# Two expert tiles of a gated cross-attention and mixture-of-experts kernel, worked on in the drain of the attention stage

## Chip, cores, metric

One core of one Trainium2 chip. The metric is the device time of one execution in microseconds; lower is better.

## The reference, cut to what matters

```python
x = x + tanh(g_xattn) * attention(layernorm(x), ctx, ctx, mask)    # 16 heads of 16, x is 8 x 512 x 256
x_flat = layernorm(x).reshape(-1, 256)
probs = softmax(x_flat @ router_w + router_b)                      # 8 experts
top_w, top_idx = top_k(probs, 2)
for e in range(8):
    h = gelu(x_flat @ expert_up[e].T)                              # 256 -> 1024
    output = output + comb[:, e:e + 1] * (h @ expert_down[e].T)    # 1024 -> 256
x = x + tanh(g_ffn) * output
```

The reference computes every expert for every row; comb is zero except for a row's two experts, so the kernel routes each of the 4,096 rows to two experts only. All of it is float32.

## The kernel before

**Stages.** First come eight rounds of attention, one for each batch of 512 rows: a prologue, seven passes of `few_body` (the first two written out, five in a loop) and `few_last`. (A second, general form of these rounds, `batches`, is chosen by a flag when the mask leaves too many keys; it does not run here.) Round b computes batch b's attention, and, for the batch before, the output projection with its residual (`few_residual`), the normalisation (`few_stats2`, `newton`, `few_normalise2`), the router's logits and the choice of two experts (`choose`). `rank` counts on TensorE how many rows stand ahead of each row in its expert, `place` turns that into a row number of the DRAM buffer `routed` (one region per expert, with the number of rows placed so far kept in `Rb`), and GpSimd scatters the normalised rows there (`scatter`, eight indirect DMAs for a batch, two batches behind the attention). `few_last` is the drain: it finishes the last two batches (`w` and `w_end` in its code), one after the other.

**The experts.** When all rows lie in `routed`, the last count of `Rb` gives the number of tiles of 256 rows for each expert, at least one (`tiles_i`: eight numbers of tiles, and eight sums of the tiles ahead). The main loop goes over the experts' tiles; the ones here are numbered 0 to 35. For a tile, TensorE multiplies in three passes of high and low parts, in four parts of the hidden dimension: `up(0)`, `up(1)`, `up(2)`, `down(0)`, `up(3)`, `down(1)`, then it transposes the rows of the next tile, then `down(2)`, `down(3)`: 48 matmuls up, 48 down, 4 transposes. ScalarE applies Gelu twice to each part (a rounded and a full copy), VectorE subtracts for the low part (`h_lo`); after the transposes ScalarE and VectorE make the high and low part of the next rows (`high_x`, `low_x`). VectorE scales the result by the gate into `ye`, and GpSimd adds it to `out` with two indirect DMAs (`added`). SyncE reads a tile's rows one tile ahead into `xe` (once `xt_full` says that the rows before were transposed), and, when the tile before has been added, its gates and row numbers into `meta`.

**Weights.** They come through one raw buffer (`up_raw`, `dn_raw`) and are split into high and low parts in two sets of tiles by parity. In an expert's first tile (`split`) ScalarE copies the next expert's four parts, one behind each pair of Gelus, and VectorE subtracts. Then ScalarE itself issues the load of the expert after that:

```python
tile(base_, nxt)
if load:
    act.wait_ge(s["w_lo"], 4 * e + 8)
    load_w(e + 2)
```

The first expert's weights are loaded by SyncE in `few_last`, copied there by ScalarE and subtracted by VectorE in `low_first`, two parts behind each of the last two `place`; the second expert's are loaded when these are done (`w_lo`).

**Orders.** Each engine's program is written out by hand. Which of the eight PSUM banks an item of a round uses is given by the tables `FEW_START`, `FEW_ROUND`, `FEW_LAST`, and `take` waits until the bank's last item has been read. In a round `few_shifted(w, 0)` waits for the maxima (`MS`) first and then issues twelve score matmuls and four with the maxima. GpSimd writes, behind the last scatter, 256 empty rows at the end of each expert's region (`pads`, sixteen indirect DMAs, `pads0_in`, `pads1_in`, `pads_in`), then adds tile results. SyncE waits for `pads_in` before it enters the second expert.

## Time and profile before

| | us |
|---|---|
| median of 3 runs (732.95 to 733.95) | 733.31 |
| the profiled execution's own time | 730.88 |
| its span, first to last instruction | 729.1 |
| TensorE busy in the span | 642.7 (88%) |
| VectorE busy | 409.4 (56%) |
| ScalarE busy | 350.8 (48%) |
| GpSimd busy | 225.6 (31%) |

Times inside the kernel count from the span's start. In the profile PE is TensorE's matmuls, PEld its weight loads, DVE is VectorE, ACT ScalarE, POOL GpSimd and SP SyncE; a q behind the name is the engine's sequencer. All matmuls of the kernel stand under one line of a helper (L795), the transposes of rounds under L857. "idle before" is the time in which the engine did nothing ahead of a group, with what released it; "issue" means that the profile shows nothing that it waited for.

### The profile page before, as it was taken

The numbers are of one execution on the slowest core, as the hardware profiler recorded it, in microseconds if no ns is written. First come the engines' busy times: TensorE is split into PE (matmuls) and PEld (weight loads), VectorE is DVE, ScalarE is ACT, GpSimd is POOL, SyncE is SP. The second block draws the span as 40 slices with busy tenths as digits, with TensorE's granted clock in tenths as the row PEclk, the third lists the DMA queues.
The fourth block names the chain that finished last, engine by engine and source line by source line (L and its number), as shares of the span: only waits on it lengthen the run. The fifth ranks groups of instructions, "written<-read, shape, count | busy, mean of one in ns | idle before, by whom it ended". The sixth has DMA issues, their size and how long they took to land.

```text
span 729.1 us, 15415 instructions
## 1 busy us (share of the span) xinstructions
PE 642.7 (88%) x5118; PEld 582.0 (80%) x5119; DVE 409.4 (56%) x1015; ACT 350.8 (48%) x626; POOL 225.6 (31%) x178
## 2 busy tenths in 40 slices
PE   2788998999999630999999999999999999999993
PEld 2556666667667420899999999999999999999993
DVE  5756988988989673536336353354363453333331
ACT  4345556556556520545446454364453454344440
POOL 2400141441443445742231313232232313132231
PEclk9999999999999855899999999999999999999997
DMA  7311323423527316464432635235344323232321
GB/s 243 92 27 35 105 75 101 161 69 103 163 66 246 117 47 222 122 167 111 101 52 43 163 55 150 51 44 160 45 122 84 52 50 44 45 44 46 45 52 22
DMA packets 74651, 68.23 MB, mean 94 GB/s; under 512 B 27648, under 2 KB 69120, under 8 KB 74624
## 3 DMA queue, kind: packets, MB, share of 16 engines
q1 hardware_dynamic: 52176, 33.99, 16.5%
q0 software_dynamic: 14576, 21.36, 15.4%
q10 hardware_dynamic: 7872, 12.58, 5.2%
q8 instruction: 10, 0.16, 0.1%
q14 instruction: 17, 0.14, 0.1%
HBM read 39.87 MB, written 25.02 MB: 89 GB/s over the span
## 4 chain that ended last, share of the span: by engine, by line
PE 71%; DVE 16%; issue 5%; ACT 3%; DMA 2%; POOL 1%; DVEq 1%; POOLq 0%; SPq 0%; ACTq 0%
PE ps L795 66%; PE ps L857 2%; PE ps L1255 2%; DVE st L1286 2%; DVE MX L1611 2%; DMA raw<-in_mask 1%; DVE lg L1470 1%; ACT xn L515 1%; POOL routed L1885 1%; DMA routed<-pay,slot_i 1%; DVE x L1648 1%; DVE nw L1307 1%; DVE nw L1305 1%; DVE nw L1303 1%; ACT prob L656 1%
## 5 line engine op out<-in xcount | busy, mean ns | idle before, releaser
L795 PE MATMUL ps<-dn_r,hr_r 128*128 128x256 f32 x1728 | 222.5, 281 | 0.0
L795 PE MATMUL ps<-xet_r,up_r 128*128 128x256 f32 x1728 | 214.1, 281 | 3.1 <-DVE xet_r L1798 1.6
L795 PEld LDWEIGHTS ps<-xet_r,up_r 128*128 128x128 f32 x1728 | 206.6, 190 | 4.9 <-issue 4.9
L795 PEld LDWEIGHTS ps<-dn_r,hr_r 128*128 128x128 f32 x1728 | 209.5, 188 | 0.0
L1972 POOL DMA_INDIRECT out_rows<-ye,meta x72 | 113.9, 1582 | 296.3 <-DVE ye L1820 276.0
L1810 DVE TENSOR_TENSOR hr_r<-hf,hr_r 128x512 fp32r<-128x512 f32 x144 | 99.6, 691 | 154.4 <-ACT hf L768 154.2
L767 ACT ACTIVATE hr_r<-ps 128x512 fp32r<-128x512 f32 x144 | 86.5, 601 | 191.2 <-PE ps L795 190.9
L768 ACT ACTIVATE hf<-ps 128x512 f32<-128x512 f32 x144 | 86.1, 598 | 0.0
L1885 POOL DMA_INDIRECT routed<-pay,slot_i x56 | 54.9, 980 | 64.5 <-DVEq L1519 49.6
L1820 DVE TENSOR_SCALAR ye<-ps,meta 128x256 f32<-128x256 f32 x72 | 31.5, 480 | 59.4 <-PE ps L795 48.7
L795 PE MATMUL ps<-KD_r,qb_r 128*128 128x512 f32 x192 | 51.6, 407 | 1.5 <-issue 1.5
L1877 POOL TENSOR_TENSOR xres<-xres,gbo_b 128x1024 f32<-128x1024 f32 x7 | 17.5, 2504 | 98.0 <-DMA xres<-in_x 97.7
L795 PEld LDWEIGHTS ps<-KD_r,qb_r 128*128 128x128 f32 x192 | 33.9, 189 | 14.6 <-issue 7.0
L750 ACT ACTIVATE xet_r<-ps 128x512 fp32r<-128x512 f32 x37 | 22.5, 609 | 45.6 <-PE ps L1210 24.2
L1798 DVE TENSOR_TENSOR xet_r<-ps,xet_r 128x512 fp32r<-128x512 f32 x37 | 25.5, 690 | 31.5 <-ACT xet_r L750 31.5
L1611 DVE TENSOR_REDUCE MX<-ps 128x8 f32<-128x512 f32 x64 | 40.4, 678 | 1.2 <-PE ps L795 1.0
L795 PEld LDWEIGHTS ps<-wo_r,OT_r 128*128 128x128 f32 x192 | 26.8, 213 | 11.8 <-DVE OT_r L1639 3.8
L656 ACT ACTIVATE prob<-ps 128x512 f32<-128x512 f32 x64 | 32.2, 628 | 6.5 <-PE ps L795 6.5
L795 PE MATMUL ps<-wo_r,OT_r 128*128 128x256 f32 x192 | 29.6, 311 | 6.0 <-DVE OT_r L1639 3.4
L795 PEld LDWEIGHTS ps<-xt_r,wq_r 128*128 128x128 f32 x96 | 18.9, 204 | 11.6 <-DVE x L1648 4.2
L795 PE MATMUL ps<-xt_r,wq_r 128*128 128x512 f32 x96 | 26.1, 426 | 1.5 <-DVE xt_r L1392 1.5
L795 PE MATMUL ps<-qb_r,KD_r 32*128 32x512 f32 x192 | 20.2, 533 | 7.3 <-ACT MS_r L661 6.3
(176 smaller groups left out, 661.1 us busy)
## 6 DMA issues: line engine op xcount, KB each, us to landing
xe<-routed SPq DMA_DIRECT2D x37, 265.0 KB
up_raw<-in_up ACTq DMA_DIRECT2D x6, 1024.0 KB, 6.0
dn_raw<-in_down ACTq DMA_DIRECT2D x6, 1024.0 KB, 8.8
xin<-in_x SPq DMA_DIRECT2D x10, 512.0 KB, 3.5
out_rows<-x SPq DMA_DIRECT2D x8, 512.0 KB, 6.1
xres<-in_x SPq DMA_DIRECT2D x7, 512.0 KB, 5.5
ctv_r<-ct_r SPq DMA_DIRECT2D x16, 128.0 KB
up_raw<-in_up SPq DMA_DIRECT2D x2, 1024.0 KB, 7.7
```

Source lines behind the costliest of these rows:

```text
L656: nc.scalar.activation(prob[:, m, p, :], ps[:, w.bank(item), :], ACT.Exp, scale=SCALE).then_inc(free[w.bank(item)], 1)
L750: nc.scalar.activation(xet[:, 0, :, :], ps[:, 5, :].rearrange("p (k n) -> p k n", k=2), ACT.Copy).then_inc(s["xt_hi"], 1)
L767: nc.scalar.activation(hr[:, 0, p, :], bank, ACT.Gelu)
L768: nc.scalar.activation(hf[:, p, :], bank, ACT.Gelu).then_inc(s["act_f"], 1)
L795: return pe.matmul(o, a, b_, start=start, stop=stop, skip_group_check=True)
L1611: v.tensor_reduce(MX[:, q, :].rearrange("p (g r) -> p g r", r=32)[:, :, 2 * m:2 * m + 2], bank.rearrange("p (g x n) -> p g x n", g=4, x=2) ...
L1798: v.tensor_tensor(xet[:, 1, :, :], ps[:, 5, :].rearrange("p (k n) -> p k n", k=2), xet[:, 0, :, :].bitcast(F32), ALU.subtract).then_inc(s[ ...
L1810: v.tensor_tensor(hr[:, 1, p, :], hf[:, p, :], hr[:, 0, p, :].bitcast(F32), ALU.subtract).then_inc(s["h_lo"], 1)
L1820: ins = v.tensor_scalar(ye[:, half, :], ps[:, 3 + half, 0:D], meta[:, half, bass.ds(e + 1, 1)], None, ALU.mult)
L1877: ins = g_.tensor_tensor(x_[:, :, :], x_[:, :, :], gbo[:, :].unsqueeze(1).to_broadcast([P, QT, D]), ALU.add)
L1885: pool.indirect_dma_start(routed, bass.IndirectOffsetOnAxis(ap=slot_i[:, slots, j, q:q + 1], axis=0), src[:, q, :], None).then_inc(s["scat ...
L1972: pool.indirect_dma_start(out, bass.IndirectOffsetOnAxis(ap=meta[:, half, 0:1].bitcast(I32), axis=0), ye[:, half, :], None, compute_op=ALU ...
```

## The change

**What it does.** The first two tiles (`EARLY = 2`) of expert 0 are worked on inside `few_last`. Their 512 rows are read into `xe_early` by `gather_early` once the scatters of the first five batches (`HELD`) have landed. The rank of batch 5, the sixth, also returns the number of rows placed so far; `place` compares it with 256 and 512 (`whole`, 0 or 1 for each tile), and `early_gate` is the gate times `whole`. So a tile that is not filled by the first five batches adds zero, and is done again in the main loop: expert 0's number of tiles is lowered by the number of whole ones, at least one, and its rows start behind them (`done`, `skipped`). The main loop's tile numbers start at 2.

**The memory.** The first expert's weights, the early rows and results, `hr` and `hf` get places that no attention tensor in use then covers. So the first weights are loaded in the prologue (`few_prologue`, `load_w(0)`) and rounded by ScalarE in the first two rounds (`high_first`). VectorE's `low_first` is spread over the drain. The second expert's load follows as before when `w_lo` reaches 4, and its copies move into early tile 1.

**The orders.** TensorE transposes the early rows before the last projections, does `up(0)` and `up(1)` behind the logits of batch 6, transposes batch 7 and takes its logits ahead of and behind the rank of batch 6, and does the rest of tile 0 and all of tile 1 behind the last rank. ScalarE, VectorE and GpSimd follow: GpSimd adds tile 0 (`add_early(0)`), writes the pads of experts 1 and 0, adds tile 1, and only then writes the pads of experts 2 to 7. Expert 0 and 1 are written out ahead of the loop on ScalarE and VectorE, expert 0 without a split of weights. In every round `few_shifted(w, 0)` now waits for the maxima behind its twelve score matmuls, and the second output projection has a bank of its own (3 for 1).

```diff
+EARLY = 2
...
-             + [(("proj", 0), 1), (("xt", 0), 0), (("rank",), 2), (("xt", 1), 5), (("proj", 1), 1), (("num", 0), 7), (("den",), 6),
+             + [(("proj", 0), 1), (("xt", 0), 0), (("rank",), 2), (("xt", 1), 5), (("proj", 1), 3), (("num", 0), 7), (("den",), 6),
...
-               (0, ("x2t", 0), 0), (0, ("x2t", 1), 1), (0, ("logits",), 5), (0, ("rank",), 6),
-               (1, ("x2t", 0), 7), (1, ("x2t", 1), 3), (1, ("logits",), 0), (1, ("rank",), 1)])
+               (0, ("x2t", 0), 0), (0, ("x2t", 1), 1), (0, ("logits",), 3),
+               (1, ("x2t", 0), 2), (1, ("x2t", 1), 0), (0, ("rank",), 1), (1, ("logits",), 3), (1, ("rank",), 1)])
...
+        xe_early = sbe("xe_early", [P, 2 * EARLY, ROW])
+        sbe("under_early", [P, 2 * 2 * KD * D - 2 * EARLY * ROW])
+        xet = sbe("xet_r", [P, 2, KD, TILE], F32R)
+        ye_early = sbe("ye_early", [P, 2 * EARLY, D])
+        hr = sbe("hr_r", [P, 2, 4, 2 * TILE], F32R)
...
+        EARLY_UP = [6, 7, 6, 7]
...
                 few_context(0)
                 load_x(2, 2)
+                load_w(0)
...
-                sp.wait_ge(s["x_in"], 16 * (B + 2))
-                load_w(0)
+                gather_early(w)
...
+            def gather_early(w):
+
+                last_q = ("q", 1)
+                sp.wait_ge(free[w.prev.bank(last_q)], w.prev.before(last_q) + 1)
+                sp.wait_ge(s["first_rows"], 16 * (EARLY + 1))
+                sp.wait_ge(s["scattered"], 16 * 8 * HELD + 16)
+                sp.dma_start(xe_early[:, :, :], routed[0:EARLY * TILE, :].rearrange("(h p) r -> p h r", p=P)).then_inc(s["x_dma"], 16)
+                sp.wait_ge(s["x_dma"], 16)
+                sp.sem_inc(s["x_dma"], 16 * (EARLY - 1))
+
...
+            sp.wait_ge(s["x_dma"], 16 * EARLY)
+            sp.sem_inc(s["meta_dma"], 16 * EARLY)
+            done = sp.value_load(tiles_i[0:1, 2 * E:2 * E + 1], min_val=0, max_val=EARLY)
+            sp.dma_start(xe[:, :, :], routed[bass.ds(within(done * TILE), TILE), :].rearrange("(h p) r -> p h r", p=P)).then_inc(s["x_dma"], 16)
...
+                if isinstance(b, int):
+                    high_first(range(2 * b, 2 * b + 2))
...
+            def high_first(parts):
+                act.wait_ge(s["w_dma"], 32)
+                for j in parts:
+                    nc.scalar.activation(w_part(0, 0, j), w_raw(j), ACT.Copy).then_inc(s["w_first"], 1)
...
+                high_x(0)
                 copy_x2t(w)
-                act.wait_ge(s["w_dma"], 32)
-                for j in range(4):
-                    nc.scalar.activation(w_part(0, 0, j), w_raw(j), ACT.Copy).then_inc(s["w_first"], 1)
...
+                for p in range(4):
+                    gelus(0, p, EARLY_UP[p])
+                high_x(1)
+                tile(1, 0, 0, True)
...
-            with act.Fori(0, E // 2 - 1) as k:
+            expert(0, 0, False, True)
+            expert(1, 1, True, True)
...
+                if held:
+                    pe.wait_ge(s["slots_done"], n)
+                    mm(o[:, QT * E:QT * E + E], onesb[:, :], Rb[:, :], True, True)
...
-                if m == 0:
-                    is_read(w.prev, ("max",))
...
+                if m == 0:
+                    is_read(w.prev, ("max",))
...
-                rank(w, B - 3, ("rank", B - 3))
+                rank(w, B - 3, ("rank", B - 3), True)
                 turn_den(w)
                 spread(w, B - 1, 0)
                 spread(w, B - 1, 1)
+                is_read(w, ("num", 1))
+                transpose_x(0)
                 projs(w_end, B - 1)
                 turn_x2(w, B - 2, pay_last)
                 logits(w)
+                pe.wait_ge(s["xt_lo"], 2)
+                pe.wait_ge(s["w_lo"], 2)
+                for item in (("den_t",), ("inv", 0)):
+                    is_read(w, item)
+                for p in range(2):
+                    up(0, 0, p, EARLY_UP[p])
+                turn_x2(w_end, B - 1)
                 rank(w, B - 2)
-                turn_x2(w_end, B - 1)
                 logits(w_end)
                 rank(w_end, B - 1)
-
-            both(pe, lambda: rounds(pe, few_prologue, few_body, few_last), lambda: batches(pe, prologue, body, tail))
...
+                for p in range(2, 4):
+                    up(0, 0, p, EARLY_UP[p])
+                count_rows()
+                pe.wait_ge(s["w_lo"], 4)
+                down(0, 0, 0, DOWN)
+                down(0, 0, 1, DOWN)
+                transpose_x(1)
+                down(0, 0, 2, DOWN)
+                down(0, 0, 3, DOWN)
+                tile(1, 0)
...
+                c(v.tensor_tensor(whole[:, EARLY:EARLY + 1], whole[:, 0:1], whole[:, 1:2], ALU.add))
+                dve.wait_ge(s["x_dma"], 16)
+                for n in range(EARLY):
+                    c(v.tensor_scalar(early_gate[:, n, :], xe_early[:, 2 * n:2 * n + 2, D + 1], whole[:, n:n + 1], None, ALU.mult))
+                low_x(0)
+                low_first(range(1))
                 dve.wait_ge(s["xn2_done"], B - 1)
-                for i in range(2):
-                    few_residual(w_end, B - 1, i, xn)
+                few_residual(w_end, B - 1, 0, xn)
+                low_first(range(1, 2))
+                few_residual(w_end, B - 1, 1, xn)
                 few_stats2(c, w_end)
                 newton(c, slice(1, 2), s["scaled"])
                 choose(c, w, B - 2, pay_last)
                 place(c, w, ("rank",), 1)
-                low_first(range(2))
+                low_first(range(2, 4))
                 choose(c, w_end, B - 1)
                 place(c, w_end)
-                low_first(range(2, 4))
-
...
+                for p in range(4):
+                    low_h(0, p)
+                count_tiles()
+                low_x(1)
+                early_y(0, DOWN)
+                for p in range(4):
+                    low_h(1, p)
+                    low_part(0, 0, p)
+                low_x(2)
+                early_y(1, DOWN)
 
...
+            def early_y(T, halves):
+                dve.wait_ge(s["down_done"], 4 * T + 8)
+                for half in range(2):
+                    ins = v.tensor_scalar(ye_early[:, 2 * T + half, :], halves[half], early_gate[:, T, half:half + 1], None, ALU.mult)
+                ins.then_inc(s["y_done"], 1)
...
+                c(v.tensor_tensor(tf[:, 0:1], tf[:, 0:1], whole[0:1, EARLY:EARLY + 1], ALU.subtract))
+                c.wait()
+                c(v.tensor_scalar(tf[:, 0:E], tf[:, 0:E], 1.0, None, ALU.max))
...
-            with dve.Fori(0, E // 2 - 1) as k:
+            expert(0, 0, False)
+            expert(1, 1, True)
+            with dve.Fori(1, E // 2 - 1) as k:
...
+                for n in range(1, EARLY + 1):
+                    pool.dma_start(routed[n * TILE:(n + 1) * TILE, :].rearrange("(h p) r -> p h r", p=P), pay_last[:, 0:2, :]).then_inc(s["first_rows"], 16)
+                    pool.wait_ge(s["first_rows"], 16 * n + 16)
...
+            def add_early(T):
+
+                pool.wait_ge(s["y_done"], T + 2)
+                pool.wait_ge(s["added"], 32 * T + 16)
+                for half in range(2):
+                    rows = xe_early[:, 2 * T + half, D:D + 1].bitcast(I32)
+                    pool.indirect_dma_start(out, bass.IndirectOffsetOnAxis(ap=rows, axis=0), ye_early[:, 2 * T + half, :], None,
+                                            compute_op=ALU.add).then_inc(s["added"], 16)
...
+                pool.wait_ge(s["x1_stored"], 16 * B + 16)
+                add_early(0)
+                pad((1, 0))
+                add_early(1)
```

**Where it moves instructions.** On TensorE, in `few_last`, from the logits of batch 6 (`rw,x2t`) on; `Cb` and `Rb` are the operands of a rank. Before:

```order
L795 MATMUL ps<-rw,x2t 128x8 x8
L795 MATMUL ps<-Cb,trib 128x32
L795 MATMUL ps<-Cb,onesb 128x24
L795 MATMUL ps<-Cb,onesb 128x16
L795 MATMUL ps<-Cb,onesb 128x8
L795 MATMUL ps<-Rb,onesb 128x32
L857 MATMUL ps<-fixed,pay 128x128 x8
L795 MATMUL ps<-rw,x2t 128x8 x8
L795 MATMUL ps<-Cb,trib 128x32
```

After:

```order
L834 MATMUL ps<-rw,x2t 128x8 x8
L834 MATMUL ps<-xet_r,up_r 128x256 x24
L896 MATMUL ps<-fixed,pay 128x128 x8
L834 MATMUL ps<-Cb,trib 128x32
L834 MATMUL ps<-Cb,onesb 128x24
L834 MATMUL ps<-Cb,onesb 128x16
L834 MATMUL ps<-Cb,onesb 128x8
L834 MATMUL ps<-Rb,onesb 128x32
L834 MATMUL ps<-rw,x2t 128x8 x8
L834 MATMUL ps<-Cb,trib 128x32
L834 MATMUL ps<-Cb,onesb 128x24
L834 MATMUL ps<-Cb,onesb 128x16
```

Twenty-four up matmuls come in behind the first logits, and the eight transposes of batch 7 (`fixed,pay`) stand ahead of the rank and not behind it. The end of the short branch on TensorE, after the change:

```order
L834 MATMUL ps<-xet_r,up_r 128x256 x24
L834 MATMUL ps<-Rb,onesb 128x8
L834 MATMUL ps<-dn_r,hr_r 128x256 x24
L1274 MATMUL ps<-fixed,xe_early 128x128 x4
L834 MATMUL ps<-dn_r,hr_r 128x256 x24
L834 MATMUL ps<-xet_r,up_r 128x256 x36
L834 MATMUL ps<-dn_r,hr_r 128x256 x12
L834 MATMUL ps<-xet_r,up_r 128x256 x12
L834 MATMUL ps<-dn_r,hr_r 128x256 x12
L1274 MATMUL ps<-fixed,xe 128x128 x4
L834 MATMUL ps<-dn_r,hr_r 128x256 x24
L303 UNCONDITIONAL_BRANCH
```

Ahead of the branch's end, where the last rank stood before, there are now the rest of tile 0 and tile 1, the latter with the transposes of `xe`, the third tile's rows. On ScalarE, the end of the loop's first tile and the load of the weights behind it. Before:

```order
L764 REGISTER_ALU
L767 ACTIVATE hr_r<-ps 128x512
L768 ACTIVATE hf<-ps 128x512
L773 ACTIVATE dn_r<-dn_raw 128x1024
L767 ACTIVATE hr_r<-ps 128x512
L768 ACTIVATE hf<-ps 128x512
L773 ACTIVATE dn_r<-dn_raw 128x1024
L749 REGISTER_ALU
L750 ACTIVATE xet_r<-ps 128x512
L778 REGISTER_ALU
L755 ISA
L755 DMA up_raw<-in_up 128x2x1024
```

After, in the same place:

```order
L788 ACTIVATE hr_r<-ps 128x512
L789 ACTIVATE hf<-ps 128x512
L786 REGISTER_ALU
L788 ACTIVATE hr_r<-ps 128x512
L789 ACTIVATE hf<-ps 128x512
L786 REGISTER_ALU
L788 ACTIVATE hr_r<-ps 128x512
L789 ACTIVATE hf<-ps 128x512
L782 REGISTER_ALU
L783 ACTIVATE xet_r<-ps 128x512
L807 DMA up_raw<-in_up 128x2x1024
L808 DMA dn_raw<-in_down 128x8x256
```

The copies of weights (`up_r<-up_raw`, `dn_r<-dn_raw`) are gone from this tile, and the load (`DMA`) stands behind its `high_x` as before. The tile is now number 2, and the next one is expert 1's first.

## Rows read from the trace of the kernel before

**Rows 1.** Engines by stretch, last idle stretch of the drain: busy us (operations), granted clock, DMA

```profile
277.00:294.40 17.40, 1.12 (x5) 0.75 (x5) 3.42 (x19) 0.60 (x1) 10.35 (x11) 0.50 0.68 222
```

**Rows 2.** TensorE in order of time: start, us, operation, idle before and its releaser

```profile
261.28 0.21 PE L795 MATMUL ps<-Cb,trib 128*128 128x32 bf16 x1 [6.24 <-DVEq L1498]
...
272.22 0.21 PE L795 MATMUL ps<-Cb,trib 128*128 128x32 bf16 x1 [4.55 <-DVEq L1498]
...
276.36 0.19 PE L795 MATMUL ps<-Rb,onesb 128*128 128x8 bf16 x1 [3.83 <-issue]
291.73 1.08 PE L1210 MATMUL ps<-fixed,xe 128*128 128x128 f32 x4 [15.18 <-DMA xe<-routed]
294.37 5.94 PE L795 MATMUL ps<-xet_r,up_r 128*128 128x256 f32 x36 [1.56 <-DVE xet_r L1798]
...
307.60 4.26 PE L795 MATMUL ps<-xet_r,up_r 128*128 128x256 f32 x36
...
315.89 0.60 PE L1255 MATMUL ps<-fixed,xe 128*128 128x128 f32 x4
...
319.16 4.25 PE L795 MATMUL ps<-xet_r,up_r 128*128 128x256 f32 x36
...
330.92 4.36 PE L795 MATMUL ps<-xet_r,up_r 128*128 128x256 f32 x36
...
342.59 4.40 PE L795 MATMUL ps<-xet_r,up_r 128*128 128x256 f32 x36
```

**Rows 3.** VectorE in order of time, the drain and the first tile

```profile
250.09 0.69 DVE L1648 TENSOR_TENSOR x<-ps,xn 128x512 f32<-128x512 f32 x1 [3.12 <-PE ps L795]
...
263.13 2.36 DVE L1743 TENSOR_TENSOR up_r<-up_raw,up_r 128x1024 fp32r<-128x1024 f32 x2
267.71 0.19 DVE L1465 TENSOR_TENSOR lg<-ps,rb 128x32 f32<-128x32 f32 x1 [2.21 <-PE ps L795]
...
273.97 0.17 DVE L1517 CAST slot_i<-l 128x8 int32<-128x8 f32 x1
...
306.33 0.68 DVE L1798 TENSOR_TENSOR xet_r<-ps,xet_r 128x512 fp32r<-128x512 f32 x1
```

**Rows 4.** ScalarE in order of time, the first tile

```profile
298.30 1.06 ACT L773 ACTIVATE up_r<-up_raw 128x1024 fp32r<-128x1024 f32 x1
...
307.13 0.42 ACTq L756 DMA_DIRECT2D dn_raw<-in_down  x1
```

**Rows 5.** GpSimd in order of time: last scatter, first and last padding, first addition

```profile
284.32 0.97 POOL L1885 DMA_INDIRECT routed<-pay,slot_i  x1 [0.30 <-issue]
...
294.45 0.97 POOL L1960 DMA_INDIRECT routed<-pads,pad_i  x1 [0.30 <-issue]
...
311.39 0.97 POOL L1960 DMA_INDIRECT routed<-pads,pad_i  x1 [0.30 <-issue]
312.66 1.62 POOL L1972 DMA_INDIRECT out_rows<-ye,meta  x1 [0.30 <-issue]
```

**Rows 6.** SyncE in order of time: the read of the first tile's rows

```profile
289.08 0.37 SPq L477 DMA_DIRECT2D xe<-routed  x1
```

**Rows 7.** DMA issues, 300 to 325 us: KB each, median us from issue to landing

```profile
dn_raw<-in_down ACTq DMA_DIRECT2D x1, 1024.0 KB, 11.8
...
routed<-pads,pad_i POOLq DMA_INDIRECT x8, 6.4
```

**Rows 8.** DMA issues, 335 to 365 us

```profile
dn_raw<-in_down ACTq DMA_DIRECT2D x1, 1024.0 KB, 7.8
```

**Rows 9.** TensorE's waits, 91.9 to 229 us: us in total, times, longest

```profile
PE ps L795 <- ACT MS_r L661: 4.2, 4, 1.1
```

**Rows 10.** VectorE's waits, 91.9 to 229 us

```profile
DVE x L1648 <- PE ps L795: 1.6, 3, 0.5
...
DVE x L1648 <- issue: 0.8, 2, 0.6
```

**Rows 11.** TensorE in order of time, the second round

```profile
65.08 1.21 PE L795 MATMUL ps<-qb_r,KD_r 32*128 32x512 f32 x12 [0.69 <-ACT MS_r L661]
```

300 lines of the change are left out of this document (168 added, 132 removed).

## The prediction

> **What bounds the kernel now.** I read the stages first, then TensorE's timeline, then who waits for whom. From 294.4 us to the end TensorE runs the expert tiles back to back: tile 1 starts at 307.60, tile 2 at 319.16, tile 3 (a new expert) at 330.92, tile 4 at 342.59 [rows 2]. So a tile costs 11.56 us, 11.76 with a change of expert, and the end moves by exactly what tile 4 moves by, if nothing waits later. Ahead of that lies the drain: from 277.0 to 294.4 us TensorE is busy 1.1 us at a granted clock of 0.50 [rows 1], and there are holes of 6.24 us before 261.28, of 4.55 us before 272.22 and of 15.18 us before 291.73, the last one until the rows of the first tile are read back [rows 2]. Two tiles of work (23.1 us) fit into holes of that size, if their inputs are there.
>
> **Does the early work count?** The reference's own router on its own inputs sends 563 rows of the first five batches to expert 0, over the 512 that two whole tiles need, and the experts' tiles are 3, 5, 3, 5, 4, 5, 6 and 5, the 36 that the trace shows. So both early tiles are valid, and the main loop has 34, of which expert 0 has one.
>
> **The drain.** The first weights are loaded and rounded in the first rounds, where ScalarE has room and SyncE has nothing to do; I cost that at nothing (without that cover: four copies of 1.06 us, the length in [rows 4]). Of the weights' low parts, two of 1.2 us go into VectorE's 3.12 us hole before 250.09, and the two others stand where two stood [rows 3]. I expect the first residual on time and the rest 0.5 us late. The small additions there (one matmul of eight columns, five VectorE operations on a few columns, each about as long as the 0.19 us of one of a choice's [rows 3]) lie in the same hole or in these 0.5 us. The read of 512 rows for the early tiles is issued when batch 4's scatters have landed, in the last full round; behind it on SyncE stand only the last two stores, behind its landing on GpSimd the scatters of batch 5, which come a batch later: nothing. The two writes of zero rows go out in GpSimd's idle first round: nothing. Up-projections 0 and 1 of tile 0 fill the 6.24 us hole. The transposes and logits of the last batch come ahead of the wait for the ranks, so that the last choice starts when VectorE has done its low parts: 263.13 + 0.5 + 2.36 = 266.0, not 267.71 [rows 3]. The last ranks then come at 270.5, not 272.22. Up 2 and 3 are 24 matmuls. 36 of them take 4.26 us, but 5.94 us after the long hole [rows 2], where the granted clock is at its half level (1.2 GHz) at first; by the difference some 14 of them ran at half. So 14 slow and 10 fast ones are 4.5 us, to 275.0 or a little later. Tile 0's 48 down matmuls and 4 transposes end at 281.5; tile 1 may start 0.5 us later (VectorE counts the tiles in between), and reaches the transposes of tile 2 after 8.29 us (307.60 to 315.89 [rows 2]) at 290.3.
>
> Those transposes need tile 2's rows, read once all scatters have landed. GpSimd issues the last sixteen scatters without a hole up to 285.3, the last at 284.32 [rows 5], and SyncE reads at 289.08 [rows 6]. The count being ready 1.7 us earlier is worth only some 0.4 us there, and reading the number of skipped tiles costs about as much: nothing, within 1 us. So tile 1 waits 1.4 us and transposes at 291.7, as tile 0 did. From there to the next tile are 3.27 us (315.89 to 319.16): 295.0.
>
> **The jump.** TensorE then leaves the branch for the main loop. No row shows this with work behind it. Lower end: 0.2 us, what a change of expert adds. Upper end: 3.83 us, the idle time before the count at 276.36, which stands behind such a jump and names no releaser [rows 2]. VectorE's last operation ahead of its signal ends at 274.14 [rows 3], so some 2.1 us of it is not the signal; I take 2.1, since this is the same jump. The Trainium skill ("Runtime: NRT & Kernel Launch", Instruction fetch mechanics) says that a taken branch out of the sequencer's window stalls until the page is fetched; that agrees with this row, and with the rule the whole 3.83 us could return. **Tile 2 starts at 297.1 instead of 319.16: 22.1 us gained so far.**
>
> **What is late next: tile 3.** Expert 0 now has one tile in the loop. Before, ScalarE issues the load of expert 2's weights at 307.13, 0.47 us ahead of tile 1's start [rows 4], and they are first copied in tile 3, more than two tiles later. Now the same load is issued 0.47 us ahead of tile 3 (297.1 + 11.76 = 308.9), which copies it at once. It took 11.8 us beside the paddings' traffic, 7.8 us without [rows 7, 8]. I take 11.8, since the paddings run beside it again: 308.4 + 11.8 = 320.2. From the first copy (298.30) to the end of the next tile's low part (307.0) are 8.7 us [rows 3, 4], so tile 4 starts at 328.9; with 7.8 at 324.9; unhindered at 320.6. Queued behind this wait on ScalarE are three pairs of Gelu, for which VectorE and TensorE's down-projections wait. The Trainium skill ("SBUF — State Buffer", The DMA setup-cost knee) fits a transfer as about 2 us plus bytes over 436 GB/s. As an estimate, the 2 MB are 6.8 us, and tile 4 would start at 323.9 by this route; the row is longer and decides.
>
> **A second wait ends at the same place.** GpSimd must now issue tile 1's additions ahead of the paddings of experts 2 to 7, and SyncE may not read tile 4's rows before these have landed. Tile 1's result is there at 295.9, its two additions take 1.92 us each (312.66 [rows 5]), to 299.7. The last of twelve paddings is issued 16.94 us after the first (294.45 to 311.39 [rows 5]): 316.6. It lands 6.4 us later [rows 7], the read takes 2.65 us (289.08 to 291.73), and 3.27 us after the transposes tile 4 starts: 328.9. At the pace of the first row (0.97 + 0.30 us each) and with the 4.8 us that the last scatter took at most (284.32 to 289.08) it would be 324.4. The two waits run side by side: 328.9, not their sum. TensorE stands still some 6 us in tile 3, and after the hole of 6.24 us its clock had fallen to half, with 1.68 us lost in the restart at 294.37; I add 1.0 (ends 0 and 1.7). **Tile 4 starts at 329.9 instead of 342.59: 12.7 us gained.** From expert 1 on every expert has three tiles or more, the load is again two tiles ahead, and I expect the old pace.
>
> **The rounds.** The first twelve score matmuls of a round no longer stand behind the copy of the maxima, for which TensorE waits 4.2 us over four rounds [rows 9]. This is worth what VectorE saves, since its chain of small operations closes the round: it waits 1.6 + 0.8 us for the output projection behind those matmuls in five rounds [rows 10]. In the two first rounds TensorE is the bound, and each gets back the 0.69 us before 65.08 [rows 11]. 2.4 + 1.4 = 3.8 us. Ends: 0, if another wait takes over; 5.6, if all of TensorE's waits for the maxima come back (4.2 + 1.4).
>
> **Sum.** 12.7 + 3.8 = 16.5 us. The profiled execution, 730.88 us, would become 714.4. The runs' median lies 2.4 us above it, at 733.31, so I forecast 716.8 us.
>
> **The rivals.**
> (a) *The next weights are not late.* If load and paddings both land before tile 3 wants them, tile 4 starts at 320.6 and the gain is 22.0 + 3.8: 707.5 us. For it: a load alone took 7.8 us. Against: tile 0 made its first copy 3.9 us after its start (294.37 to 298.30), so tile 3 wants the weights at 312.8, and even that load lands at 316.2. Chance 0.07.
> (b) *The rounds give nothing.* VectorE is behind by its own operations, and the early copies sit in ScalarE's queue ahead of two copies of numerators: 720.6 us. For it: VectorE's waits for TensorE in five rounds come to little more than 2.4 us. Chance 0.15.
> (c) *The early tiles are slow.* TensorE's granted clock is 0.50 from 277.0 to 294.4. If the new work does not raise it, tiles 0 and 1 take up to 10 us more, of which 1.4 are hidden; with the jump's upper end I price this at 5 us: 721.8 us. Chance 0.13.
> (d) *Nothing is skipped, and it is slower.* If expert 0 had under 256 rows in the first five batches (between 256 and 511 one tile would count), both early results would be multiplied by zero and all 36 tiles run again. The first real tile would start at 297.1, the second at 308.7 against 307.60: 1.1 us lost. GpSimd's queue would hold the addition of that first tile until 317.9; it would land at 325.1, the next result follow at 328, where TensorE wants to go on at 324.3: 3.7 us more. 738.1 us if the rounds give nothing, 734.3 if they do; 736.2 as the middle. The count of 563 speaks against it. Chance 0.03.
> The forecast itself has 0.62.
>
> **How the numbers follow.** The unknown ends around the forecast (load 7.8 or 11.8, jump 0.2 or 3.8, clock 0 or 1.7, rounds 0 or 5.6) give 708 to 723 when all fall one way; holding 8 in 10, with (b) and (c) inside and (a) left out, I take 709 to 724. A measurement of this kernel tells about 0.2% (1.5 us) from no change. Faster takes all of the forecast, (a), (b), (c): 0.97, from which I leave 0.02 for (c) going much further than priced. So faster 0.95, same 0.02, slower 0.03.
>
> **What would show it.** In the new profile: matmuls of the first tile between 255 and 261 us; the rows of tile 2 read near 289; TensorE idle about 1.4 us before their transposes and about 2 us behind tile 1; a hole of some 6 to 8 us inside the second tile of the loop, with ScalarE waiting for the weights and SyncE for the paddings; tile starts from there on 12 to 13 us earlier than before, plus the rounds' share; no wait of the first score matmuls for the maxima. It would be wrong if that hole is absent (nearer 707), if up 2 starts later than 271, or if the loop starts after 300.

## The result and the profile after

The changed kernel takes 724.51 us (median of 4 runs, 724.12 to 725.29), the kernel before 733.63 us on the same chip (732.95 to 734.55): a ratio of 0.9888, 95% interval 0.9868 to 0.9909. It is faster by 1.1%, some 9 us where I forecast 16.5, and the time lies just above my range of 709 to 724. Two executions of the runs below, one of g4_swap and one of the kernel before beside it, took some 2,200 us and are left out of every number.

The page of the profile after: span, busy time by engine, TensorE and its granted clock over 40 slices.

```profile
span 722.3 us, 15339 instructions
...
PE 657.5 (91%) x5119; PEld 596.3 (83%) x5120; DVE 410.0 (57%) x1024; ACT 348.4 (48%) x625; POOL 224.3 (31%) x180
...
PE   2788998999999669789999999999999999999993
...
PEclk9999999999999779899999999999999999999997
```

TensorE in order of time (start, us, operation, idle before and its releaser), the drain and the first tiles, the places of [rows 2]:

```profile
253.57 4.62 PE L834 MATMUL ps<-xet_r,up_r 128*128 128x256 f32 x24
...
268.18 0.21 PE L834 MATMUL ps<-Cb,trib 128*128 128x32 bf16 x1 [6.41 <-DVEq L1561]
...
268.33 5.47 PE L834 MATMUL ps<-xet_r,up_r 128*128 128x256 f32 x24
273.60 0.23 PE L834 MATMUL ps<-Rb,onesb 128*128 128x8 bf16 x1
...
280.20 4.53 PE L834 MATMUL ps<-xet_r,up_r 128*128 128x256 f32 x36
...
289.11 0.66 PE L1274 MATMUL ps<-fixed,xe 128*128 128x128 f32 x4 [0.16 <-DMA xe<-routed]
289.52 3.05 PE L834 MATMUL ps<-dn_r,hr_r 128*128 128x256 f32 x24
296.42 6.81 PE L834 MATMUL ps<-xet_r,up_r 128*128 128x256 f32 x36 [3.85 <-issue]
...
311.15 4.57 PE L834 MATMUL ps<-xet_r,up_r 128*128 128x256 f32 x36 [0.43 <-issue]
...
321.33 2.38 PE L834 MATMUL ps<-dn_r,hr_r 128*128 128x256 f32 x12 [2.73 <-DVE hr_r L1865]
323.51 1.05 PE L1274 MATMUL ps<-fixed,xe 128*128 128x128 f32 x4
324.21 3.67 PE L834 MATMUL ps<-dn_r,hr_r 128*128 128x256 f32 x24
327.72 4.48 PE L834 MATMUL ps<-xet_r,up_r 128*128 128x256 f32 x36
```

Tiles 0 and 1 run where before there were holes, as the change says. Tile 2 begins at 296.42 instead of 319.16, tile 3 waits in its middle for what ScalarE and VectorE make of expert 2's weights (2.73 us before 321.33), and tile 4 begins at 327.72 instead of 342.59: 14.9 us earlier. Engines by stretch over tiles 0 and 1 (as [rows 1]) show a granted clock of 0.88:

```profile
268.00:293.00 25.00, 24.24 (x182) 23.60 (x182) 17.15 (x48) 11.23 (x19) 19.82 (x18) 0.88 0.55 174
```

ScalarE's load for expert 2 and its first copy of it in tile 3:

```profile
308.44 0.48 ACTq L808 DMA_DIRECT2D dn_raw<-in_down  x1
...
318.35 1.06 ACT L798 ACTIVATE up_r<-up_raw 128x1024 fp32r<-128x1024 f32 x1 [4.39 <-DMA dn_raw<-in_down]
```

But the end moves by 6.8 us (729.1 to 722.3 of span), not by 14.9. The other 8 us are lost where nothing waits. TensorE in order of time, one tile in the middle, before the change:

```profile
456.42 0.60 PE L1255 MATMUL ps<-fixed,xe 128*128 128x128 f32 x4
456.78 3.07 PE L795 MATMUL ps<-dn_r,hr_r 128*128 128x256 f32 x24
459.69 4.26 PE L795 MATMUL ps<-xet_r,up_r 128*128 128x256 f32 x36
463.78 1.53 PE L795 MATMUL ps<-dn_r,hr_r 128*128 128x256 f32 x12
...
467.98 0.60 PE L1255 MATMUL ps<-fixed,xe 128*128 128x128 f32 x4
```

After it, a tile of an odd expert (3), then one of an even expert (4):

```profile
456.20 0.60 PE L1274 MATMUL ps<-fixed,xe 128*128 128x128 f32 x4
456.55 3.12 PE L834 MATMUL ps<-dn_r,hr_r 128*128 128x256 f32 x24
459.51 4.48 PE L834 MATMUL ps<-xet_r,up_r 128*128 128x256 f32 x36
463.83 1.60 PE L834 MATMUL ps<-dn_r,hr_r 128*128 128x256 f32 x12
...
468.15 0.60 PE L1274 MATMUL ps<-fixed,xe 128*128 128x128 f32 x4
...
492.36 0.60 PE L1274 MATMUL ps<-fixed,xe 128*128 128x128 f32 x4
...
504.08 0.60 PE L1274 MATMUL ps<-fixed,xe 128*128 128x128 f32 x4
```

From one tile's transposes to the next's are 11.56 us here before the change (11.55 and 11.66 in turn over the tiles, 11.6 in the mean), 11.95 after it with odd experts, 11.72 to 11.77 with even ones. No row has an idle time, the granted clock is 1.00 in both, and each kind of matmul is slower: from the start of the 36 up-projections to that of the next group 4.09 us before, 4.32 after. Some 0.34 us on each of 18 tiles of odd experts and 0.14 on each of 13 of even ones are the 8 us. Below, "a tile" is this distance between transposes, read off in each run's trace.

### The profile page after: what moved, and what is told of

The parts are those of the page before. It is cut to its first block, busy times and chain, and to the rows that moved or that the text cites. A ratio compares the mean times of both kernels' runs of the same rounds, so it can differ in the third digit from the quotient of the medians.

```text
span 722.3 us, 15339 instructions
## 1 busy us (share of the span) xinstructions
PE 657.5 (91%) x5119; PEld 596.3 (83%) x5120; DVE 410.0 (57%) x1024; ACT 348.4 (48%) x625; POOL 224.3 (31%) x180
## 4 chain that ended last, share of the span: by engine, by line
PE 67%; DVE 18%; issue 6%; DMA 3%; ACT 3%; POOL 1%; DVEq 1%; POOLq 0%; SPq 0%; ACTq 0%
PE ps L834 63%; DVE MX L1684 2%; DVE st L1349 2%; PE ps L1274 2%; PE ps L896 2%; DMA dn_raw<-in_down 1%; DVE lg L1533 1%; DMA raw<-in_mask 1%; ACT xn L538 1%; DVE OT_r L1712 1%; DVE x L1721 1%; ACT prob L685 1%; POOL routed L1992 1%; DVE mv L1352 1%; DVE xt_r L1455 1%
## 5 line engine op out<-in xcount | busy, mean ns | idle before, releaser
L834 PE MATMUL ps<-xet_r,up_r 128*128 128x256 f32 x1728 | 225.0, 288 | 5.7 <-issue 5.5
L834 PE MATMUL ps<-dn_r,hr_r 128*128 128x256 f32 x1728 | 227.2, 284 | 2.7 <-DVE hr_r L1865 2.7
L834 PEld LDWEIGHTS ps<-xet_r,up_r 128*128 128x128 f32 x1728 | 217.1, 195 | 7.4 <-issue 7.3
L834 PEld LDWEIGHTS ps<-dn_r,hr_r 128*128 128x128 f32 x1728 | 213.9, 191 | 2.9 <-DVE hr_r L1865 2.9
L2102 POOL DMA_INDIRECT out_rows<-ye,meta x68 | 106.7, 1570 | 296.6 <-DVE ye L1925 276.6
L1925 DVE TENSOR_SCALAR ye<-ps,meta 128x256 f32<-128x256 f32 x68 | 29.8, 479 | 55.1 <-PE ps L834 51.1
L538 ACT ACTIVATE xn<-xin,nw 128x256 f32<-128x256 f32 x36 | 18.7, 590 | 16.6 <-DVE nw L1372 16.5
```

The source lines that it names most:

```text
L538: ins = nc.scalar.activation(dst[:, q, 0:D], x_[:, q, :], ACT.Identity, scale=nw[:, 1, k, q:q + 1], bias=nw[:, 4, k, q:q + 1])
L834: return pe.matmul(o, a, b_, start=start, stop=stop, skip_group_check=True)
L1925: ins = v.tensor_scalar(ye[:, half, :], ps[:, 3 + half, 0:D], meta[:, half, bass.ds(e + 1, 1)], None, ALU.mult)
L2102: pool.indirect_dma_start(out, bass.IndirectOffsetOnAxis(ap=meta[:, half, 0:1].bitcast(I32), axis=0), ye[:, half, :], None, compute_op=ALU ...
```

## The experiments

Every kernel ran beside the kernel before on the same chip; the latter's median was 733.7 to 734.3 us each time. Up to tile 2 the profiled executions of different kernels differ by some us with no edit there (with unchanged early tiles, tile 2's transposes stood between 288.1 and 297.2 us), at granted clocks between 0.90 and 1.00 over stretches of 60 us. So I read a cause from the trace, as distances inside it, and take the median for the whole.

**Which part of the change slows the tiles?** Three parts alone, in the kernel before. e1_layout: the tensors' places in memory.

```diff
-        xin = sba("xin", [P, QT, D])
...
+        xe_early = sbe("xe_early", [P, 4, ROW])
...
+        up_1 = sbe("up_r1", [P, 2, KD, FF], F32R)
...
+        up_r = [sbe("up_r0", [P, 2, KD, FF], F32R), up_1]
```

> The kernel before with only the changed kernel's places in on-chip memory (attention and expert tensors at the same addresses as after the change; no early tile, no other order). The open question is why the changed kernel's expert tiles take 11.95 us where the expert is odd and 11.74 where it is even, against 11.61 before. Theory M (the place in memory sets the pace of the matmuls): tiles of 11.95 and 11.74 us here too, 36 of them, so about 8 us slower than before, 741 us. Theory C (the place of the matmuls' code) and theory W (the added wait in each tile): tiles as before, 11.55 to 11.66 us, and the time of before within 1 us.

Measured: 742.39 us, ratio 1.0105 (1.0068 to 1.0143), 8.7 us slower than before with nothing else changed. In the traces the tiles account for all of it: from tile 1's transposes to the last ones it takes 9.2 us longer. The tiles are those of the changed kernel, 11.95 us for odd experts and 11.72 to 11.77 for even ones. TensorE, a tile of expert 3 in this run:

```profile
451.20 0.60 PE L1261 MATMUL ps<-fixed,xe 128*128 128x128 f32 x4
...
463.15 0.60 PE L1261 MATMUL ps<-fixed,xe 128*128 128x128 f32 x4
```

e2_code: only the place of the loop in TensorE's program.

```diff
                 rank(w, B - 1)
+                for _ in range(206):
+                    mm(ps[:, 6, 0:E], onesb[:, :], Rb[:, :], True, True)
+                for _ in range(10):
+                    pe.sem_inc(s["passed"], 1)
```

> The kernel before with 206 matmuls and 10 semaphore instructions more on TensorE in the branch that these inputs never take, so that the code of the expert loop lies as far down TensorE's program as after the change (its body at instruction 3051, not 2835). Theory C: tiles of 11.7 to 11.95 us, 5 to 10 us slower than before. Theories M and W: no change, within 1 us of before, tiles of 11.55 to 11.66 us.

Measured: 733.61 us, ratio 1.0007 (0.9987 to 1.0027); tiles of 11.56 us without the 11.66 between them. Not the cause.

e3_wait: only the added wait.

```diff
                     pe.wait_ge(s["x_dma"], 16 * T + 32)
+                    pe.wait_ge(s["xt_lo"], T + 2)
```

> The kernel before with the one wait that the changed kernel's tile has more on TensorE (ahead of the transposes, on the low parts of the rows, which are there long before). Theory W: about 0.25 us more in each of 36 tiles, some 8 us slower. Theories M and C: within 1 us of before.

Measured: 734.26 us, ratio 0.9998 (0.9981 to 1.0015), tiles of 11.55 and 11.66. Not the cause.

**What of the places?** In bytes from the start of a partition, even experts' up weights, odd experts' and the rows lie at 49696, 82464 and 117472 before the change, at 178880, 90784 and 58016 after it; down weights and hidden values have the same distances, modulo 256, as up weights and rows. Modulo 256 the weights lie 64 bytes past the rows before; after the change 32 with even experts and 0 with odd ones. f1, f3 and f4 are the changed kernel with pads. In f1 the odd weights move by 64 bytes and the even ones by 32 (shown); in f3 rows and hidden values move by 64, the odd weights by 128, the even ones by 96; in f4 all of them begin at a multiple of 128. In f1 the rows stay where the change put them, and in f3 the weights lie 32 bytes past a multiple of 128, as the slow ones did, so the three tell the distance from the place of either tensor alone.

```diff
+        sbe("move_weights", [P, 16])
         up_1 = sbe("up_r1", [P, 2, KD, FF], F32R)
...
-        sbe("under_first", [P, 12160])
+        sbe("under_first", [P, 12152])
```

> The changed kernel with the two experts' weights moved: odd experts' by 64 bytes, even experts' by 32 (both then begin 96 bytes past a multiple of 128; rows and hidden values stay at 32 past one). Before the change weights were at 32 and rows at 96, and tiles took 11.61 us; after it odd weights and rows are both at 32 (11.95 us), even weights at 64 and rows at 32 (11.74 us). Theory R (what counts is the distance between the two operands, modulo 128 bytes: 64 is good, 0 bad): tiles of 11.6 us with odd and even experts, 718 us. Theory A (what counts is where each operand itself begins): rows at 32 are bad, tiles stay at 11.95 us with both, 727 us. Theory F (what counts is how far apart the tensors lie, not bytes modulo 128): no change, 11.95 and 11.74, 724.5 us.

> The changed kernel with rows and hidden values 64 bytes further up and the weights at 32 past a multiple of 128: the residues of before (weights 32, rows 96), at otherwise new places. Theories R and A: tiles of 11.55 to 11.66 us with odd and even experts; 34 tiles give back 8 us: 716 to 718 us. Theory F: 11.95 and 11.74 us, 724.5 us.

> The changed kernel with weights, rows and hidden values all at a multiple of 128 bytes. Theory R: distance 0, so tiles of 11.95 us with both, 727 us. Theory A: tiles of 11.6 us or less, 716 us or less, if a multiple of 128 (or 64) is a good place by itself. Theory F: 724.5 us.

Measured: f1 716.06 us (ratio 0.9754, 0.9727 to 0.9781), f3 717.22 us (0.9768, 0.9726 to 0.9809), f4 729.34 us (0.9930, 0.9900 to 0.9959). Tiles: 11.56 in f1; 11.56 and 11.66 in f3; 11.95 with all experts in f4, where each of these tensors stands on a multiple of 128. The distance decides, and a pad of 64 bytes in one place and 32 in another gives the changed kernel its 8 us. A tile of f1:

```profile
454.02 0.60 PE L1275 MATMUL ps<-fixed,xe 128*128 128x128 f32 x4
454.38 3.07 PE L835 MATMUL ps<-dn_r,hr_r 128*128 128x256 f32 x24
457.29 4.25 PE L835 MATMUL ps<-xet_r,up_r 128*128 128x256 f32 x36
461.38 1.53 PE L835 MATMUL ps<-dn_r,hr_r 128*128 128x256 f32 x12
...
465.58 0.60 PE L1275 MATMUL ps<-fixed,xe 128*128 128x128 f32 x4
```

**The same in the kernel before**, the other way round, and other distances. b1_before_moved has one pad of 96 bytes ahead of the odd weights and one ahead of the rows.

```diff
+            if i == 1:
+                sbe("move_odd", [P, 24])
...
+        sbe("move_rows", [P, 24])
         xet = sbe("xet_r", [P, 2, KD, TILE], F32R)
```

> The kernel before with no change but two pads of 96 bytes in on-chip memory: one ahead of the odd experts' weights, one ahead of the rows. Weights of even experts are then at 32 past a multiple of 128, of odd ones at 0, rows and hidden values at 32 (they were at 96). Theory R (the distance of the two operands modulo 128 bytes sets the pace: 64 gives 11.6 us a tile, 0 gives 11.95, 32 gave 11.74): even experts 0 apart, 11.95 us; odd ones 96 apart, 11.74 us if what counts is how near they are either way. 18 tiles of each: 6.1 + 2.5, some 8 to 9 us slower than before, 742 us. Rival: the slow tiles need something else of the changed kernel's layout as well: 11.6 us and the time of before.

Measured: 740.73 us, ratio 1.0091 (1.0059 to 1.0124); 11.84 us with even experts, 11.73 with odd ones. The even ones should have been 11.95. Modulo 128 the distance is 0 there, as in f4, but modulo 256 it is 128: the larger modulus matters a little too.

h2_96_192, the changed kernel with distances of 192 and 96 (pads of the same kind):

> The changed kernel with the weights moved so that odd experts' lie 192 bytes from rows and hidden values (modulo 256), even experts' 96. So far: 0 apart 11.95 us a tile, 32 and 224 apart 11.74, 128 apart 11.84, 64 apart 11.58. If it is the nearness to a multiple of 128 that counts: 192 is as good as 64 (11.58), 96 as 32 (11.7): 717 to 718 us. Rival: only 64 is good, both tiles 11.7 to 11.9 us, 721 us or more.

Measured: 718.54 us (0.9804, 0.9764 to 0.9843); 11.47 us with 192, the shortest of all, and 11.83 with 96. So it is not simply nearness to a multiple of 128. TensorE, a tile at 192, then one at 96:

```profile
453.39 0.60 PE L1275 MATMUL ps<-fixed,xe 128*128 128x128 f32 x4
...
464.86 0.60 PE L1275 MATMUL ps<-fixed,xe 128*128 128x128 f32 x4
...
489.23 0.60 PE L1275 MATMUL ps<-fixed,xe 128*128 128x128 f32 x4
...
501.06 0.60 PE L1275 MATMUL ps<-fixed,xe 128*128 128x128 f32 x4
```

k2_before_192, the kernel before with 128 bytes (32 elements) ahead of the rows and no other edit:

> The kernel before with one pad of 128 bytes ahead of the rows, so that weights lie 192 bytes (modulo 256) from rows and hidden values, not 64. If the distance sets the pace: 36 tiles of 11.47 instead of 11.61 us, 5 us faster, 729 us. If the fast tiles of h2_96_192 hang on something else: 11.6 us and 733.7 us.

Measured: 731.81 us, ratio 0.9970 (0.9950 to 0.9990): 2.5 us faster, half of what I expected. Tiles are 11.47 us throughout, but tile 2 has a new wait of 0.27 us for hidden values and is 11.94 long, and five of the seven changes of expert take 0.1 to 0.15 us more.

**Which pair of operands?** h1_up_only sets the up pair 64 apart and the down pair 0; k3_down_only is its mirror.

```diff
+        sbe("move_hidden", [P, 16])
         hr = sbe("hr_r", [P, 2, 4, 2 * TILE], F32R)
```

> f1_weights64 with hidden values 64 bytes further up too: the up-projections' operands are 64 bytes apart (modulo 256), the down-projections' 0. If each matmul's own two operands count: the 36 up matmuls as in f1_weights64 (next group 4.09 us behind), the 12 down matmuls as in the changed kernel (1.44 us, 24 in 2.96), a tile 11.74 to 11.77 us, 34 of them 6 to 7 us slower than f1_weights64's 716 us: 722 us. Rival (the places as a whole, what ScalarE and VectorE write and read beside it): both kinds fast or both slow, 716 or 724 us.

> The changed kernel with the down-projections' operands 64 bytes apart and the up-projections' 0, the mirror of h1_up_only. If each matmul's own pair counts and the two add up: 11.95 with both at 0, 11.63 with only up at 64, 11.56 with both at 64, so only down at 64 gives about 11.88: 722 us. If one bad pair spoils both: 11.95 us, 724.5 us. If the down pair matters as much as the up pair: 11.75 us, 718 us.

Measured: h1 717.62 us (0.9785, 0.9750 to 0.9821), tiles of 11.63; k3 723.20 us (0.9865, 0.9836 to 0.9893), tiles of 11.74. Both pairs count, the up pair more, and they do not add up: from 11.95 us, moving up alone saves 0.32 us, down alone 0.21, both together 0.39 (f1), less than the sum. Both of my numbers were off. The group of 36 up-projections and the start of the next, in h1, then in k3:

```profile
456.02 4.26 PE L835 MATMUL ps<-xet_r,up_r 128*128 128x256 f32 x36
460.12 1.58 PE L835 MATMUL ps<-dn_r,hr_r 128*128 128x256 f32 x12
```

```profile
459.81 4.47 PE L836 MATMUL ps<-xet_r,up_r 128*128 128x256 f32 x36
464.12 1.52 PE L836 MATMUL ps<-dn_r,hr_r 128*128 128x256 f32 x12
```

The long groups follow their own two operands. The 36 up-projections take 4.10 us in h1 (4.09 in f1) and 4.31 in k3 (4.32 in the changed kernel). The 24 down-projections take 2.96 us in h1 and in the changed kernel, 2.91 in k3 and in f1. That speaks against the rival of h1's forecast, the places as a whole. What does not add up lies in the groups of 12, which take 1.36 to 1.44 us in these runs; why is open.

**The rounds alone.** e4_rounds is the kernel before with the change's two edits there.

```diff
-... (("xt", 1), 5), (("proj", 1), 1), ...
+... (("xt", 1), 5), (("proj", 1), 3), ...
...
-                if m == 0:
-                    is_read(w.prev, ("max",))
                 banks = [take(w, ("st", m, p)) for p in range(4)]
...
+                if m == 0:
+                    is_read(w.prev, ("max",))
```

> The kernel before with only the change's two edits of the rounds (the projection in bank 3, and the wait for the maxima behind the 24 matmuls of the shifted scores). My prediction gave this 3.8 us (12 waits of 4.2/13 us each way); the trace of the changed kernel has the last maxima 2.4 us and the last output projection 3.2 us earlier. So 2.4 to 3.8 us faster than before. Rival: the edits give nothing by themselves, and the earlier drain came from the new places of the attention tensors: within 0.5 us of before.

Measured: 730.77 us, ratio 0.9958 (0.9941 to 0.9975): 2.9 us faster. My term of 3.8 us was of the right kind and a little large.

**The wait in tile 3.** Three ways to shorten it. g1_load_pads (on the changed kernel as it is) issues expert 2's load ahead of tile 2 and the padding ahead of tile 1's additions; g2_load (on f1) only the load; g3_load_wait is g2 with SyncE's wait for the padding later.

```diff
                 add_early(0)
-                pad((1, 0))
+                pad((1, 0, *range(2, E)))
                 add_early(1)
...
-            pad(range(2, E))
...
-            expert(0, 0, False, True)
+            act.wait_ge(s["w_lo"], 8)
+            load_w(2)
+            expert(0, 0, False, False)
```

> The changed kernel with expert 2's weights loaded as soon as expert 1's are split (issued at about 293 us, not 307.95), and the padding of experts 2 to 7 written ahead of the second early addition (last issue at about 308, not 311.56). My prediction put a wait of 8.7 us on the late load in tile 3 and called the pads' wait the next. Theory of both: the first copy of tile 3 comes at 313.5 (not 318.35), the tile's transposes at about 320 instead of 323.51, tile 4 about 3.5 us earlier and the end with it: 721 us. Rival: the earlier load runs into the padding and the row reads, the rows of tile 3 or 4 come late in turn, and less than 1 us is gained: 724 us.

Measured: 728.95 us (0.9921, 0.9891 to 0.9952). It gains nothing: by the medians it is 4 us slower than the changed kernel, by the ratios to the kernel before 2.4 us, and the two intervals touch. Its span is 5.3 us longer, and some 2.4 us of that are a third wait, the rival's: tile 1's additions now stand behind 16 paddings on GpSimd, SyncE reads tile 2's gates only when those have landed, and VectorE's scaling of tile 2 and all behind it waits for the gates. VectorE, then TensorE:

```profile
320.89 0.88 DVE L1927 TENSOR_SCALAR ye<-ps,meta 128x256 f32<-128x256 f32 x2 [8.79 <-DMA meta<-routed]
```

```profile
323.34 2.92 PE L836 MATMUL ps<-dn_r,hr_r 128*128 128x256 f32 x12 [5.03 <-DVE hr_r L1867]
```

Another 3.5 us lie ahead of tile 2 (its transposes at 292.63, not 289.11), where no edit was made; other traces differ as much there, and I did not find why. Tile 2 itself is 0.7 us shorter.

> f1_weights64 with expert 2's weights loaded as soon as expert 1's are split, and nothing else. The wait of TensorE for the first split of tile 3 (3.11 us there) goes; then the rows of tile 4, whose read stands behind all padding on SyncE (issued at 319.55), are waited for: the transposes at about 323.2 instead of 324.53, and 0.5 us less clock lost: 1 to 1.8 us faster than f1_weights64, 714.5 us. Rival: the rows were not late, the whole wait goes: 4 us, 712 us.

> g2_load, and SyncE waits for the padding of experts 2 to 7 only ahead of expert 1's last tile, whose turn it is to read rows of expert 2. Then neither weights nor rows are late: tile 3 as long as any other, its transposes at 320.7 instead of 324.53 and tile 4's 11.6 us behind instead of 12.7: 5 us faster than f1_weights64, 711 us. Rival: the early load or the additions run late and a third wait takes their place, as in g1_load_pads: 713 us or more.

Measured: g2 710.68 us (0.9668, 0.9628 to 0.9708), g3 709.91 us (0.9672, 0.9635 to 0.9709). g2's trace is of its execution of 717.51 us, which is some 7 us behind f1's by the transposes of tile 2. From there on it shows what the load is worth: tile 3 takes 11.97 us from transposes to transposes, with no wait for weights or rows, and from tile 2's transposes to tile 5's it takes 4.9 us less than f1. The load alone is worth the 5 us, my rival was right, and what I called a second wait that ends at the same place does not decide. The load had held up the padding too: SyncE's read behind it is issued 3.4 us after the last padding in g2 (319.87, 323.22), 7.4 us after it in the changed kernel (311.56, 318.94). g3 can't be told from g2. Both beat the kernels before and after. TensorE in g3: the first tile of the loop, tile 3 and tile 4.

```profile
297.94 5.99 PE L845 MATMUL ps<-xet_r,up_r 128*128 128x256 f32 x36 [3.65 <-issue]
...
311.79 4.36 PE L845 MATMUL ps<-xet_r,up_r 128*128 128x256 f32 x36 [0.40 <-issue]
...
323.45 4.26 PE L845 MATMUL ps<-xet_r,up_r 128*128 128x256 f32 x36
```

k1_best, g3 with both weights at a distance of 192:

> g3_load_wait (709.9 us, tiles of 11.56) with all weights 192 bytes from rows and hidden values, as the odd experts' in h2_96_192: 33 tiles of 11.47, 3 us faster, 706 to 707 us. If 192 was good only for the odd experts' place: 710 us.

Measured: 711.36 us (0.9696, 0.9655 to 0.9738), no gain. Its tiles are 11.46 and 11.66 us in turn, where h2's were 11.47 at the same odd addresses. In k1's own last expert, also odd and at these addresses, they are 11.47 throughout. So a second, smaller effect, which is not the address alone, decides between an even pace and one that alternates; e2_code, where only code moved, made it even. It stays open.

**The jump.** g4_swap is g3 with the two branches of TensorE's and ScalarE's programs in the other order.

```diff
-            with eng.If(fast == 1):
-                short()
+            if eng is nc.tensor or eng is nc.scalar:
+                with eng.If(fast == 0):
+                    general()
+                with eng.Else():
+                    short()
```

> g3_load_wait, with the two branches in the other order in the programs of TensorE and ScalarE: the general one first, the one taken right ahead of the main loop, so that the jump between the second and the third tile leads to the next instruction. If the 3.97 us hole ahead of tile 2's up-projections is the price of a jump over 1995 instructions, it shrinks to the 0.4 us of a loop's end, and the 36 matmuls behind it take 4.4 us, not 6.8: 4 to 6 us faster than g3_load_wait, less up to 2 us at the start, where the other jump now is: 706 to 709 us. Rival: the price hangs on the jump, not on how far it goes: no gain, 711 us.

Measured: 722.62 us, the median of three executions that lie far apart, 716.50 to 723.91 (0.9800, 0.9729 to 0.9870): 13 us slower than g3 by the medians. TensorE, from the start of the program to tile 4 (the execution of 723.91 us):

```profile
22.52 1.97 PE L913 MATMUL ps<-fixed,xn 128*128 128x128 f32 x8 [6.69 <-issue]
...
300.77 4.36 PE L851 MATMUL ps<-xet_r,up_r 128*128 128x256 f32 x36
308.96 2.73 PE L851 MATMUL ps<-dn_r,hr_r 128*128 128x256 f32 x12 [3.84 <-DVE hr_r L1882]
...
339.65 2.71 PE L851 MATMUL ps<-dn_r,hr_r 128*128 128x256 f32 x12 [5.03 <-DVE hr_r L1882]
```

The hole ahead of tile 2 is gone, and its 36 matmuls take 4.36 us, so it was the price of a long jump. But the other jump now costs 6.69 us at the start (1.24 in g3, where the same transposes start 5.9 us earlier), and VectorE, whose branches I did not swap, makes the same long jump at the same time as before: its next operation stands behind 6.44 us of "issue", and TensorE waits 3.84 us for it. GpSimd, whose branches stay as they were too, stands 3.21 us behind "issue" before its next padding (0.30 in g3). Later its additions come late, and with them the gates, as in g1: 6.8 us more from tile 4's transposes to tile 5's than in g3. VectorE:

```profile
308.14 1.90 DVE L1882 TENSOR_TENSOR hr_r<-hf,hr_r 128x512 fp32r<-128x512 f32 x3 [6.44 <-issue]
...
338.04 0.88 DVE L1942 TENSOR_SCALAR ye<-ps,meta 128x256 f32<-128x256 f32 x2 [8.01 <-DMA meta<-routed]
```

The forecast that the hole would close held; that the kernel would gain by it did not.

## Why the prediction was right and wrong

The step that failed is its last one ahead of the rounds: "From expert 1 on every expert has three tiles or more, the load is again two tiles ahead, and I expect the old pace." No wait is left from tile 4 on, as it says. The pace is not the old one: 31 tiles lose 8 us. The diff shows the cause in plain sight, as new places for weights, rows and hidden values, and I had priced those at nothing. e1_layout puts the same loss on the kernel before, f1_weights64 takes it from the changed kernel, and 716.06 us is then 0.7 us from the 716.8 that I forecast.

That nearness is partly luck, since other terms missed in both directions. Step by step, with my times set 3.8 us earlier for the rounds, which come ahead of them all:

- *The rounds.* 3.8 us forecast, 2.9 measured in e4; in the two traces the last round's first score matmuls start 3.1 us earlier (225.94, not 229.07). Rival (b), nothing, is out.
- *The drain.* Last ranks 266.7 forecast, 268.18 measured; the last projections take 5.49 us where they took 4.43. Up 2 and 3 take 5.3 us, from 268.33 to the count, where I had 4.5. Tile 2's transposes at 287.9 forecast, 289.11 measured. They wait 0.16 us for the rows, where I expected 1.4: TensorE itself was later. Rival (c), slow early tiles, is out: the granted clock over tiles 0 and 1 is 0.88, and tile 1 reaches its transposes after 8.9 us, where 8.3 were usual before.
- *The jump.* I took 2.1 us out of 0.2 to 3.83, and 3.85 came. My reason, that part of the old 3.83 had been a signal on its way, was wrong: the whole came back. The Trainium skill ("Runtime: NRT & Kernel Launch", Instruction fetch mechanics) says that a taken branch out of the sequencer's window stalls until its target is fetched. g4 agrees with that: with the target next to the branch's end the hole is gone.
- *The restart.* Not in my sum: behind the jump's hole the 36 up-projections take 6.81 us, 2.2 more than in tile 3, at a granted clock of 0.50 from 296.4 to 300. I had allowed for this only behind the wait in tile 3. Tile 2 starts at 296.42, not 293.3, and ends another 3 us later than an ordinary tile would.
- *Tile 3.* The load is late, as forecast: issued at 308.44, first copied 9.9 us later, where I had 11.8. The stall is shorter than I thought, 2.73 us of TensorE's time and some 1.6 us of slow clock behind it (321.33 to 327.72, against 4.7 us for the same matmuls in later tiles). Rival (a), no wait, is out here and was had by an edit in g2. The padding's wait, which I saw ending at the same place, decides nothing once the load is early. (The row at 294.45 in [rows 5] is the fifth of sixteen paddings, not the first; for the twelve that I counted it is the right one.) The knee that the Trainium skill fits ("SBUF — State Buffer", The DMA setup-cost knee) gives 6.8 us as an estimate for these 2 MB alone; here they took 9.9 beside the paddings.
- *Tile 4.* 326.1 forecast, 327.72 measured. Up to here the sum of 16.5 us was 1.6 too large.
- *From there on.* 0 forecast, 8 us lost.

Rival (d), nothing skipped, is out: 34 tiles follow in the loop, so both early tiles counted.

The pace could not have been read from the trace of before, where all tiles had one distance. But that it was a term with an unknown price could: each tile is 96 matmuls with no idle time between them, 36 tiles are 57% of the span, and the change moved both operands of every one.

## What to carry to other kernels

When an edit moves tensors in on-chip memory, compare the pace of the untouched inner loop before and after, group by group, before looking for waits; where matmuls run back to back, try a pad of 64 bytes between the two operands' tensors. When work moves ahead of a branch's end, price the jump at what the trace shows of it with nothing taken off, and the slow clock behind the hole as a term of its own. Where a wait is removed by issuing something earlier, look at the queue it is put ahead of: moving padding ahead of two additions ate up what the earlier load had saved.

## What the runs showed of the hardware

The pace of fp32r matmuls (128x128 weights, 256 columns) depends on where their two operands lie relative to each other. Mean length of a tile of 96 of them and 4 transposes, by the distance from rows to weights modulo 256 bytes, with both pairs at the same distance:

| distance | tile, us | in |
|---|---|---|
| 0 | 11.95 | after (odd), e1 (odd), f4 |
| 32 | 11.74 | after (even), e1 (even) |
| 64 | 11.56 to 11.61 | before, f1, f3 |
| 96 | 11.83 | h2 (even) |
| 128 | 11.84 | b1 (even) |
| 192 | 11.47 to 11.56 | h2 (odd), k2, k1 |
| 224 | 11.73 | b1 (odd) |

That is 4% between the best and the worst, with no idle time and a granted clock of 1.00. The distances 96, 128 and 224 were each measured in one kernel only. The Trainium skill ("TensorE: Matmul & The Clock Gate", Part 2: What happens when you issue a matmul) says that TensorE has two independent read ports, so that loading the next weights does not take bandwidth from the running matmul. The runs here do not bear out that the two reads are wholly free of each other: where one operand lies relative to the other changes the pace, and the measurement decides. The mechanism was not shown; 160 was not tried, nor other types or shapes.

A long jump costs TensorE 3.6 to 4.0 us in the eleven traces that have it behind work (3.85 after the change, 3.65 in g3), 6.69 at the start of g4 (of which 1.24 stand there in g3 too), and VectorE 6.44 in g4; the restart behind it takes 6 to 7.2 us for 36 matmuls that otherwise take 4.3.
